# Left positions of two items at once, turned quadrants, and an end written out by hand

**Profile.** One profiled execution on the slowest core, in us unless ns is written; L12 is line 12 of the kernel. 1 busy time (PEld: TensorE's weight loads), 2 busy tenths in 40 slices (PEclk: granted clock), 3 DMA queues, 4 the chain that ended last, 5 costly groups with the idle time before them and its releaser, 6 DMA issues.

```text
span 2055.0 us, 65576 instructions
## 1 busy us (share of the span) xinstructions
PE 1900.9 (93%) x24910; PEld 1421.2 (69%) x24910; DVE 1516.1 (74%) x3818; ACT 1336.7 (65%) x3004; POOL 1299.6 (63%) x1746
## 2 busy tenths in 40 slices
PE   5899999999999999999999998778999999999976
PEld 3777777777777777777777776545666666666554
DVE  4788888888889888888988885557665656565631
ACT  1387777777777777777777763066666756676641
POOL 5787777777777777777777775435454535444431
PEclk8799999999999999999999999799999999999989
DMA  6000000100010000100000002286555455555500
GB/s 219 12 10 2 2 2 2 53 3 2 2 53 2 2 2 2 53 2 2 3 2 8 10 11 65 81 209 176 147 144 154 126 155 136 144 141 143 137 7 16
DMA packets 100915, 125.61 MB, mean 61 GB/s; under 512 B 8397, under 2 KB 88539, under 8 KB 96209
## 3 DMA queue, kind: packets, MB, share of 16 engines
q1 hardware_dynamic: 99406, 118.96, 21.2%
q0 software_dynamic: 1200, 2.46, 0.4%
HBM read 66.88 MB, written 54.51 MB: 59 GB/s over the span
## 4 chain that ended last, share of the span: by engine, by line
PE 60%; DVE 20%; issue 12%; ACT 2%; POOL 2%; DMA 2%; SPq 1%; DVEq 0%; POOLq 0%; ACTq 0%
PE bank L1015 8%; PE bank L1092 5%; PE bank L1353 4%; DVE rden L1557 4%; PE bank L927 4%; PE bank L1095 3%; DVE rden L1556 3%; PE bank L1256 3%; PE bank L1342 3%; PE bank L974 2%; PE bank L1361 2%; PE bank L1214 2%; PE bank L1288 2%; PE bank L937 2%; DVE mx L1496 2%
## 5 line engine op out<-in xcount | busy, mean ns | idle before, releaser
L555 POOL TENSOR_TENSOR sc<-sc,ext 77x924 f32<-77x924 f32 x160 | 316.8, 1980 | 55.8 <-DVE sc L1491 54.2
L761 ACT ACTIVATE pT<-bank 77x462 f32<-77x462 f32 x320 | 158.8, 545 | 187.4 <-PE bank L937 186.4
L1491 DVE TENSOR_TENSOR sc<-bank,cst 77x924 f32<-77x924 f32 x160 | 178.1, 1113 | 80.1 <-PE bank L927 80.0
L802 ACT ACTIVATE ej<-ej,mn 128x159 f32<-128x159 f32 x480 | 198.1, 417 | 49.1 <-DVE mn L1641 48.9
L1015 PE MATMUL bank<-wc,gel 128*128 128x192 f32 (+1 forms) x1200 | 215.8, 330 | 5.4 <-DVE k_last L1548 3.4
L1015 PEld LDWEIGHTS bank<-wc,gel 128*128 128x128 f32 (+1 forms) x1200 | 196.1, 187 | 14.8 <-issue 10.5
L560 POOL TENSOR_TENSOR sc<-sc,mx 77x924 f32<-77x924 f32 x80 | 139.3, 1741 | 84.7 <-DVE mx L1496 84.7
L1496 DVE TENSOR_REDUCE mx<-sc 77x12 f32<-77x924 f32 x160 | 175.9, 1100 | 0.1
L937 PEld LDWEIGHTS bank<-cst,sc 77*77 77x77 f32 x1920 | 159.4, 151 | 21.7 <-issue 11.5
L937 PE MATMUL bank<-cst,sc 77*77 77x77 f32 x1920 | 163.3, 236 | 9.3 <-DVE sc L1491 9.0
L647 POOL TENSOR_SCALAR rs<-mv 128x1 f32<-128x1 f32 x80 | 24.8, 311 | 230.8 <-DVE mv L1651 230.1
(11 more groups left out here) (188 smaller groups left out, 5279.2 us busy)
## 6 DMA issues: line engine op xcount, KB each, us to landing
pos_scratch<-pos_out SPq DMA_DIRECT2D x128, 285.0 KB, 4.4
pos_in<-pos_scratch SPq DMA_DIRECT2D x32, 954.0 KB, 5.3
pos_scratch<-pos_out SPq DMA_DIRECT2D x128, 71.2 KB, 2.7
pos_in<-pos_scratch SPq DMA_DIRECT2D x32, 238.5 KB, 5.7
row<-in_rows SPq DMA_DIRECT2D x5, 672.0 KB, 5.2
pat<-in_patches SPq DMA_DIRECT2D x21, 153.0 KB
hc<-h_in SPq DMA_DIRECT2D x32, 96.0 KB
out<-yj SPq DMA_DIRECT2D x32, 96.0 KB
```

Of the source, the lines that this page charges most:

```text
L555: nc.gpsimd.tensor_tensor(sc[:, k, :, :], sc[:, k, :, :], e.broadcast_to([TXT, NH, TXT]), ALU.add).then_inc(biased.sem, 1)
L761: nc.scalar.activation(pT[:, 6 * half:6 * half + 6, :].rearrange("p h k -> p (h k)"), bank[half][0:TXT, 0:6 * TXT], ACT.Identity).then_inc ...
L802: nc.scalar.activation(e, e, ACT.Exp, bias=mn[:, p, k:k + 1], scale=-1.0, accum_out=dn[:, p, k:k + 1]).then_inc(ex_ok.sem, 1)
L1491: V.tensor_tensor(dst, src, msk, ALU.mult).then_inc(masked.sem, 1)
```

**Old kernel.**

| what | value |
|---|---|
| median of 3 runs | 2058.27 us (2058.18 to 2060.12) |
| profiled execution, its own time | 2056.77 us |
| its span | 2055.0 us |
| TensorE matmuls (PE) busy | 1900.9 us, 93% |
| VectorE (DVE) busy | 1516.1 us, 74% |
| ScalarE (ACT) busy | 1336.7 us, 65% |
| GpSimd (POOL) busy | 1299.6 us, 63% |
| share of TensorE in the chain that ended last | 60% |
| mean granted TensorE clock | 0.975 |

**Reference program.**

```python
q = grouped_proj(query, Wq).reshape(b, s, N_HEAD, D_HEAD) * SCALE
k = grouped_proj(query, Wk, bk).reshape(b, s, N_HEAD, D_HEAD)
v = grouped_proj(query, Wv, bv).reshape(b, s, N_HEAD, D_MODEL // N_HEAD)
content_score = jnp.einsum('bind,bjnd->bnij', q + r_w_bias * SCALE, k)
r_head = jnp.einsum('td,dnh->tnh', position_embeds, r_kernel)
pos_score = jnp.einsum('bind,tnd->bnit', q + r_r_bias * SCALE, r_head)
pos_score = rel_shift_gather(pos_score, s, shift=1)
attn_prob = jax.nn.softmax(content_score + pos_score, axis=-1)
attn_vec = jnp.einsum('bnij,bjnd->bind', attn_prob, v).reshape(b, s, D_MODEL)
attn_out = attn_vec @ Wo + bo
h = query + attn_out
...
```

**Change tried.** The left position scores are computed for two items at once, every second step, on all eight 64x32 tiles of the array, into banks 2 to 5 and a buffer and DRAM area of their own. The products of weights and values go to banks 0 to 2, one for each head of a group, and the quadrant turns with the head; the rows of `w_o` are reordered to match. `TURN_AT` and two calls change places at `i == 1` of the text stage. The fronts of a group come a little earlier, with a ring (`RH`) of 14 instead of 12. The loop ends at step 31 (before: 37), and what is left is written out in a fixed order with banks of its own.

```diff
-TURN_AT = {0: (("h", 1, 0), ("n", -1, 1)), 1: (("h", 1, 1), ("n", -1, 2)), 2: (("h", 1, 2),), 4: (("n", -1, 3),),
+TURN_AT = {0: (("h", 1, 0), ("n", -1, 1)), 1: (("n", -1, 2), ("h", 1, 1)), 2: (("h", 1, 2),), 4: (("n", -1, 3),),
...
-FRONT_AT = {0: ((0, 4), (1, 0)), 1: ((1, 1),), 2: ((1, 2),), 3: ((1, 3),)}
+FRONT_AT = {0: ((1, 0), (1, 1)), 1: ((1, 2),), 2: ((1, 3),), 3: ((1, 4),)}
...
+UP_BANKS = {(LG - 1, 3): (6, 7), (LG - 1, 4): (6, 7), (LG - 1, 5): (4, 5), (LG, 0): (6, 7), (LG, 1): (0, 5),
+            (LG, 2): (6, 7), (LG, 3): (0, 5), (LG, 4): (6, 7), (LG, 5): (0, 5)}
+DOWN_BANKS = {LK - 3: 1, LK - 2: 2, LK - 1: 3, LK: 1, LK + 1: 2, LK + 2: 1, LK + 3: 2, LK + 4: 3}
+WO_BANKS = {LK + 2: 6, LK + 3: 7, LK + 4: 0}
...
+            def copy_weighted(n):
+                need(act, pvj_ps, n, 1)
+                need(act, wo_ps, JTL * (n // JG - 1), (first_of(n) + S - 1) // 128 + 1)
+                nc.scalar.activation(at[:, :, first_of(n):first_of(n) + S], bank0[:, 0:3, 0:S], ACT.Identity).then_inc(at_ok.sem, 1)
...
-                    if 0 <= n - 2 < G * STEPS:
+                    if i != 1 and 0 <= n - 2 < G * STEPS:
                         transposes(n - 2)
                     for which, lag, j in TURN_AT.get(i, ()):
                         if is_group(t + lag):
                             transpose_rows(which, t + lag, j, scored)
+                    if i == 1 and 0 <= n - 2 < G * STEPS:
+                        transposes(n - 2)
...
                     if g == 0:
-                        need(pe, pt_act, n - 2, 1)
+                        need(pe, at_ok, n - 2, 1)
...
+            def left_positions(m, part):
+
+                x = xT[:, (m // JG) % 2, :, :]
+                first = first_of(m)
+                hh, k = (0, 2) if part == 0 else (2, 1)
                 for g in range(4):
-                    rows = group_rows(g)
-                    h = 3 * (g // 2) + 2 * (unit - 6)
-                    last = mm(bank[unit % 4][32 * g:32 * g + 32, 0:k * WIN], x[rows, g // 2, first + KL:first + S],
-                              rx[rows, h:h + k, 0:WIN], start=True, stop=True, tile_position=(64 * (g % 2), 32 * g))
-                last.then_inc(pos_ps.sem, 1)
+                    rows, c = group_rows(g), g // 2
+                    for item in range(2):
+                        q = 64 * c + 32 * item
+                        last = mm(bank[2 + 2 * part + g % 2][q:q + 32, 0:k * WIN],
+                                  x[rows, c, first + item * S + KL:first + item * S + S],
+                                  rx[rows, 3 * c + hh:3 * c + hh + k, 0:WIN], start=True, stop=True, tile_position=(64 * (g % 2), q))
+                last.then_inc(left_ps.sem, 1)
...
+                        q = 32 * ((g + hh) % 4)
+                        mm(bank[hh][q:q + 32, 0:S], vj[:, n % 3, 3 * g + hh, :], pt[:, hh, g, 0:S],
+                           start=True, stop=False, tile_position=(0, q))
...
-                        rows = slice(32 * g, 32 * g + 32)
-                        last = mm(bank[5][rows, hh * S:(hh + 1) * S], vl[rows, n % 3, hh, :], ptk[rows, hh, 0:S],
-                                  start=False, stop=(hh == 2), tile_position=(32 * g, 32 * g))
+                        rows, q = slice(32 * g, 32 * g + 32), 32 * ((g + hh) % 4)
+                        last = mm(bank[hh][q:q + 32, 0:S], vl[rows, n % 3, hh, :], ptk[rows, hh, 0:S],
+                                  start=False, stop=True, tile_position=(32 * g, q))
...
+            n = B - 1
+            free67(n)
+            up(LG - 1, 3)
+            transposes(n, B)
+            gelus_done(LG - 1, 3)
+            up(LG - 1, 4)
+            weighted(n)
...
+            up(LG - 1, 5)
+            need(pe, pt_dve, n, 2)
+            turn_back(LK + 1, bank[3])
+            gelus_done(LG - 1, 4)
+            for k in range(LK + 2, LK + 5):
+                project_tile(k, bank[WO_BANKS[k]])
+            need(pe, at_ok, n, 1)
+            need(pe, xn_ok, LK + 1, 1)
+            for k in range(LK - 3, LK):
+                down_tile(k, bank[DOWN_BANKS[k]])
+            gelus_done(LG - 1, 5)
+            turn_back(LK + 2, bank[4])
+            need(pe, r3_ok, LK + 3, 1)
+            up(LG, 0)
...
```

More of the change, by code:

```diff
@@ L68 @@
 TILES = JGROUPS * JTL
-LAST_STEP = 4 * (JGROUPS - 1) + 9
-RH = 12
+RH = 14
 WIN = S + 31
@@ L74 @@
 SCR_MAIN = 128 * MAIN_ROW
-SCR = SCR_MAIN + 128 * LEFT_ROW
+SCR_LEFT = 128 * LEFT_ROW
+SCR = SCR_MAIN + 2 * SCR_LEFT
 KL = S - 32
@@ L322, in early_fusion @@
         tk_ps, tk_ok, vv_ps, vv_ok = sig("tk_ps", 2), sig("tk_ok", 2), sig("vv_ps"), sig("vv_ok", 2)
-        pos_ps, pos_dve, pos_act = sig("pos_ps", 8), sig("pos_dve", 4), sig("pos_act", 4)
-        pos_written = [sig(f"pos_written{p}", 128) for p in range(2)]
+        pos_ps, pos_dve, pos_act = sig("pos_ps", 6), sig("pos_dve", 3), sig("pos_act", 3)
+        left_ps, left_dve, left_act = sig("left_ps", 2), sig("left_dve", 2), sig("left_act", 2)
+        pos_written = [sig(f"pos_written{p}", 64) for p in range(2)]
+        left_written = [sig(f"left_written{p}", 64) for p in range(2)]
         pos_back = [sig(f"pos_back{p}", 32) for p in range(2)]
@@ L365, in hidden_job, with up_banks @@
             return None
-        steps = range(-5, LAST_STEP + 1)
+        steps = range(-5, B)
+        last_downs = sorted(DOWN_BANKS)
+        def up_banks(g, unit):
+            return UP_BANKS.get((g, unit), (6, 7))
         def first_of(n):
@@ L382, in positions_of, with left_pair, left_of, left_stored @@
                 dst = pos_out[:, 3 * unit:3 * unit + 2, :]
-            elif unit < 6:
+            else:
                 first = 2 if unit == 4 else 5
                 dst = pos_out[:, first:first + 7:6, :]
[L386 to L389, removed]
+            return dst, bank[unit % 4][:, 0:2 * WIN].rearrange("p (h w) -> p h w", h=2)
+        def left_pair(u):
+            return u + 3 if u % 2 and is_item(u + 3) else None
+        def left_of(par, part):
+            if part == 0:
+                return pos_left[:, par, 0:2, :], bank[2 + par][:, 0:2 * WIN].rearrange("p (h w) -> p h w", h=2)
+            return pos_left[:, par, 2, :], bank[4 + par][:, 0:WIN]
+        def left_stored(engine, q):
+            if q >= 0:
+                engine.wait_ge(left_written[q % 2].sem, (q // 2 + 1) * left_written[q % 2].per)
         def positions_written(engine, n):
@@ L485, in write_positions, with left_base, write_left @@
                     sp.dma_start(bass.AP(pos_scratch.tensor, base + 32 * c * MAIN_ROW - 32 * c, [[MAIN_ROW, 32], [1, NH * WIN]]),
[L486 to L490, removed]
+                                 pos_out[rows, :, :].rearrange("p h w -> p (h w)")).then_inc(pos_written[p].sem, 16)
+            def left_base(n):
+                return pos_scratch.offset + 2 * SCR_MAIN + (n % 4) * SCR_LEFT
+            def write_left(m):
+                q = m // 2
+                for p in range(2):
+                    if q >= 2:
+                        sp.wait_ge(pos_back[p].sem, (q - 1) * pos_back[p].per)
+                need(sp, left_dve, q, 2)
+                need(sp, left_act, q, 2)
+                for item in range(2):
+                    for c in range(2):
+                        first = 64 * c + 32 * item
+                        sp.dma_start(bass.AP(pos_scratch.tensor, left_base(m + item) + 64 * c * (LEFT_ROW - 1),
+                                             [[LEFT_ROW, 32], [32 * (LEFT_ROW - 1), 2], [1, 3 * WIN]]),
+                                     pos_left[first:first + 32, :, :, :].rearrange("p r h w -> p r (h w)")
+                                     ).then_inc(left_written[q % 2].sem, 16)
             def read_positions(n):
@@ L508, in _ @@
                     write_positions(u + 2)
[L509 to L512, removed]
+                if left_pair(u) is not None:
+                    write_left(left_pair(u))
+                for k in jobs(DOWN_J_AT, u):
+                    store_result(k)
                 if is_item(u + 2):
                     read_positions(u + 2)
+            for k in last_downs:
+                store_result(k)
             for r in range(3):
@@ L695, in _, with hidden_root @@
                     nc.gpsimd.tensor_tensor(hc[0:m, k % RH, :], hc[0:m, k % RH, :], jrow[0:m, 3, :], ALU.add).then_inc(hb_j.sem, 1)
+            def hidden_root(k):
+                inverse_root(rs4, mv4, rows_of(k), k, EPS, mv4_ok, ve4_ok, rs4_ok, x4_ok)
+            for hh in range(3):
+                normalise(B - 1, hh)
+            normalise_left(B - 1)
+            attention_norm(LK + 1)
+            hidden_root(LK + 1)
+            attention_norm(LK + 2)
+            attention_norm(LK + 3)
+            hidden_root(LK + 2)
+            attention_norm(LK + 4)
+            hidden_root(LK + 3)
+            hidden_root(LK + 4)
         @block.scalar
@@ L836, in copy_positions, with copy_left @@
                 nc.scalar.activation(dst, src, ACT.Identity).then_inc(pos_act.sem, 1)
```

(136 more changed lines are left out.)

95 lines of the change are left out of this document (45 added, 50 removed).

**Estimate beforehand.** TensorE was taken to set the joint stage's pace. Savings of 22 (left positions), 10 (quadrants), 9 (text) and 18 us (end) sum to 59 us, less some for new waits: 2003 us, range 1985 to 2024.

**After the run.** The edit saved 2.9% of the run time.

The changed kernel takes 1998.63 us in the median (1998.14 to 2000.87, 4 runs), the kernel before 2059.19 us beside it: a ratio of 0.9705, 95% interval 0.969 to 0.9719, or 60.6 us less.

A forecast was written before the change was run, and what follows sets the result against it.

The forecast's parts named there:

- TensorE sets the pace of the joint stage: Joint stage: TensorE is busy 48.31 of 50 us, so shortening its instructions should shorten the stage; other engines have slack.
- Paired left positions: Joint stage: a pair of items costs about 1.33 us against 1.35 us per item, saving 22 us over 32 items.
- Turned quadrants: Joint stage: an item's twelve 32x32 products on twelve tiles take 0.69 instead of 1.01 us, saving 10 us.
- Text order: Text stage: turning the up product's last tile ahead of the text transposes removes most of 14.6 us waits; 9 us taken.
- The end: From 1950 us on: TensorE idles 30.1 us; reordered projections, down tiles and separate gelu banks fill some 18 us.
- The way to the other side: Joint stage: items wait for ScalarE's copy freeing content-score banks; 2 us each returns 64 us, about 2066 us; slower 0.02.

**Why the prediction was right in the time and wrong in its parts.**

The change made the kernel 60.6 us faster (2059.2 to 1998.6 us), where about 55 us were forecast. The main cause is the order of TensorE's work in two places and the turned quadrants; the paired left positions, the largest term of the forecast, added next to nothing. Put back one at a time in the changed kernel, the four parts cost 22.4 us (text order), 23.4 us (written-out end), 16.2 us (quadrants) and 1.3 us (left positions), 63.3 us together. The earlier fronts of a group with their longer ring, and a down tile that now stands ahead of the turning back, were not put back alone. In the regular steps little is left for them: four items went from 83.06 to 80.32 us, and the quadrants (1.84 us) and the left positions (0.93 us) account for that.

- **TensorE sets the pace of the joint stage, so each us it saves counts.** This step failed in part, because it holds only where no other chain is about to end. The 32x32 products of weights and values stand just ahead of the projection from which the next step's layer norm starts; with them put back on four tiles the kernel took 2014.8 us, every saved us lost again. The left positions stand between that projection and the turning back of the normed rows, which waits for the chain of VectorE and GpSimd begun by it. With them computed singly again the kernel took 1999.9 us, though TensorE then spent some 19 us more on them (2.4 us in four items).
- **Paired left positions, 22 us.** The price of the pair was right: 1.35 us from start to start for two items, 1.33 us forecast. The gain was not: of 2.4 us in four items, 1.05 us became waits, 0.45 us went at the preceding products of 190 columns, which overlap with the next row less when its tiling differs (0.85 or 0.93 instead of 0.67 us), and the start of the stage lost 2.5 us in its first nine items. 1.3 us remained. That the wait is not the whole account shows with an up product moved into it: then pairing was worth 2.5 us (1996.0 single, 1993.5 us paired), still far below 19.
- **Turned quadrants, 10 us.** Right in mechanism, too small: the products fell from 0.94 to 0.46 us, not to 0.69 us. The rate had been taken from 64x32 products of 190 columns; undoing the turn cost 16.2 us. How far the products would speed up was a guess by the nearest row.
- **Text order, 9 us.** Right in mechanism, half the size. The wait of the up product vanished wholly, and no later wait replaced it: a group of 8 sequences takes 59.4 instead of 60.4 us, 18 us over the stage, which is more than the 14.6 us that the list of waits showed. With the order alone put back the kernel took 2021.0 us. Two things were mis-sized: a part was taken off for later copies of the weights, whose loss did not come, and the list showed 0.77 us a group where the wait cost 1.0 us, since the row behind it started without its overlap and ran longer.
- **The end, 18 us.** Right in mechanism, somewhat small. With the end run by the old loop, and all else as changed, the kernel took 2022.0 us. Idle time fell from 23.8 to 8.7 us, as forecast; the other 7.5 us is shorter busy time of the same matmuls, most of it with the higher granted clock, 0.97 against 0.88, which the sum had no term for.
- **The way to the other side,** a wait of each item for ScalarE's copy of the weighted values out of the banks that content scores want, did not come: in the regular steps no wait of TensorE stands before the content scores. (2 us an item on top of 2003 us would have been 2067 us, not 2066.)

The forecast of 2003 us came out because terms that were too small (37 us for text, quadrants and end, measured 62 us) made up for one that was too large (22 us, measured 1.3 us). That the total came so close is luck; that each of the three saved something was foreseen.

What stays open is the exact worth of the text order, 18 to 22 us: the runs with the old order spread over 7.5 us, and the profiled one began its text stage 4.1 us late, as a run with the new order did too (3.8 us). What shortens the end's busy time beyond the clock, some 1.5 us by the ratio of the clocks (an estimate), is not shown either.

**What to carry to other kernels.**

On an engine that is busy 97% of a loop, ask of each instruction between which two events of the other engines it stands: work ahead of the start of a chain counts in full (16.2 us for the quadrants), work beside a chain that has little slack counts at most up to that slack (1.3 us of 19 for the left positions, of which a change of tiling and the start of the stage took their part). The idle time that a list of waits shows fell short of the cost of the wait: 0.77 us listed were 1.0 us a group. Filling a wait uncovers the next one behind it: moving an up product ahead of the turning back took away 6.0 us of waits in 16 items and gained 0.9 us there. A run-out of tens of us deserves an order of its own; here it gave 23 us.

**What the runs showed of the hardware that was not expected.**

Twelve 32x32 products on twelve tiles took 0.46 us against 0.94 us on four tiles taken three times, with three banks in both cases. A group of 64x32 products took 0.67 us when products on the same tiling followed and 0.85 us when 128x128 ones did without a wait. In the regular steps a row behind one of another tiling overlapped with it by at most 0.08 us, a row behind one of the same tiling by 0.15 us or more. VectorE's x of 128x192 took 0.38 us, and 1.09 us when a multiply of GpSimd had begun less than 0.1 us before it. In the end of the kernel, 386 records of matmuls were busy 64.53 us at a granted clock of 0.88 with 23.8 us of idle time among them, and 387 of the same work 56.99 us at 0.97 with 8.7 us: in that stretch 15.1 us less waiting went with 7.5 us less busy time.
